# Three value steps of an image made two, with three probability buffers, a new step order and six expert slots

## What was changed

`pv0` now takes the first two groups of heads and `pv2` the third; `pv1` is gone. The probabilities have a buffer for each of the three groups. To make room, `SLOTS_B`, the number of slots in the expert stage, goes from eight to six (the input tile keeps eight, as the corner patches lie in it). The steps of every engine stand in a new order: in the first half of TensorE's list `zt` stands alone between two pairs of score units, `com1` and `qbT` together, and in the second half `norm` stands between two units of one pair. Some steps lag further behind (`rank:-6` and `scatter:-6` in place of -4), and the loads run further ahead.

```diff
--- before.py
+++ after.py
@@ -50,7 +50,7 @@
 H_SLOTS = 8
 X_SLOTS = 4
 TURN = 8
-SLOTS_B = 8
+SLOTS_B = 6
 NOWHERE = 1 << 20
 WP = 112
 WC = 4 * D + 2
@@ -62,16 +62,16 @@
 
 
 
-PE_ORDER = ("s0:0 s1:0 pv2:-1 s2:0 s3:0 qaT:1 qbT:1 patch0:4 s4:0 s5:0 norm:-1 patch1:4 s6:0 s7:0 attnT:-2 zt:4 "
-            "s8:0 s9:0 pv0:0 s10:0 s11:0 patch2:4 s12:0 s13:0 pv1:0 s0:1 s1:1 pv2:0 s2:1 s3:1 com0:-2 com1:-2 "
-            "s4:1 s5:1 qbT:2 qaT:2 attnT:-1 s6:1 s7:1 pv0:1 s8:1 s9:1 com1:-1 rank:-4 norm:0 s10:1 s11:1 pv1:1 "
-            "s12:1 s13:1 com0:-1").split()
-ACT_ORDER = ("s0:0 s1:0 copy:-1 s2:0 s3:0 cos:2 s4:0 s5:0 s6:0 s7:0 s8:0 s9:0 s10:0 s11:0 s12:0 s13:0 s0:1 s1:1 "
+PE_ORDER = ("attnT:-3 norm:-2 rank:-6 s0:0 s1:0 pv2:-1 s2:0 s3:0 com1:-3 qbT:1 s4:0 s5:0 com0:-3 attnT:-2 s6:0 "
+            "s7:0 patch0:4 s8:0 s9:0 patch1:4 qaT:1 s10:0 s11:0 pv0:0 s12:0 s13:0 zt:4 s0:1 s1:1 pv2:0 s2:1 s3:1 "
+            "patch2:4 s4:1 s5:1 com0:-2 s6:1 norm:-1 s7:1 com1:-2 s8:1 s9:1 qaT:2 qbT:2 s10:1 s11:1 pv0:1 s12:1 "
+            "s13:1").split()
+ACT_ORDER = ("s0:0 s1:0 s2:0 s3:0 s4:0 s5:0 s6:0 s7:0 copy:-1 s8:0 s9:0 cos:2 s10:0 s11:0 s12:0 s13:0 s0:1 s1:1 "
             "s2:1 s3:1 copy:0 s4:1 s5:1 s6:1 s7:1 s8:1 s9:1 s10:1 s11:1 s12:1 s13:1").split()
-DVE_ORDER = ("angle:3 ln2:-3 qaT:1 norm:-1 qbT:1 qv:2 qb:2 embedA:4 qa:2 qv:3 qb:3 attnT:-2 ln1:4 embedB:4 ln1:5 "
-            "choose:-4 com0:-2 com1:-2 qbT:2 attnT:-1 qaT:2 qa:3 ln2:-2 com1:-1 rank:-4 norm:0 angle:4 com0:-1").split()
-POOL_ORDER = ("rstd2:-4 rstd1:4 scatter:-4 scatter:-3").split()
-SP_ORDER = ("vrest:0 loadA:4 tscore:0 texts:4 vrest:1 loadB:4").split()
+DVE_ORDER = ("qaT:0 qbT:0 attnT:-3 ln2:-4 norm:-2 rank:-6 qbT:1 com1:-3 com0:-3 angle:2 angle:3 attnT:-2 ln2:-3 "
+            "qaT:1 qv:2 qb:2 qa:2 embedA:4 ln1:4 qv:3 qb:3 embedB:4 com0:-2 qa:3 norm:-1 choose:-4 com1:-2 ln1:5").split()
+POOL_ORDER = ("rstd1:2 rstd2:-4 scatter:-6 scatter:-5").split()
+SP_ORDER = ("tscore:2 texts:4 loadA:6 vrest:1 loadB:6 vrest:2").split()
 JOBS = ("patchA", "patchB", "norm", "attnT", "qaT", "qbT", "com0", "com1", "rank")
 JOB_OF = {"patch0": "patchA", "patch2": "patchB"}
 
@@ -287,7 +287,7 @@
         q_b = sb("q_b", [128, 2, NT * NH, 4, DK], f16)
         qa_T = sb("qa_T", [128, 2, NG, TK], f16)
         qb_T = sb("qb_T", [128, 2, NG, TK], f16)
-        probs = sb("probs", [128, 2, HG, 2, T])
+        probs = sb("probs", [128, NG, HG, 2, T])
         probs_rest = sb("probs_rest", [128, 2, HG, T])
         o_T = sb("o_T", [128, 2, 128 * NT])
         recip = sb("recip", [128, NT * HG, NG])
@@ -317,7 +317,7 @@
         ends = sb("ends", [1, NE])
         gaps = sb("gaps", [1, NE])
 
-        in_sb = sb("in_sb", [128, SLOTS_B, TJ, ROW])
+        in_sb = sb("in_sb", [128, max(SLOTS_B, 8), TJ, ROW])
         w_sb = sb("w_sb", [128, SLOTS_B, WC])
         x2_sb = sb("x2_sb", [128, 2, TJ, D])
         turned = sb("turned", [96, 2, 2, TB])
@@ -599,18 +599,18 @@
                 src = pair_ps[u % 2]
                 if u < 2:
                     if u == 0 and img.back(2).exists:
-                        act.wait_ge(pv_done, img.n(NG, 1 - 2 * NG))
+                        act.wait_ge(pv_done, img.n(2, -3))
                     out_, src = probs_rest[0:32 * NG, img.two, 2 * u:2 * u + 2], src[0:32 * NG, :, 0:T]
                 else:
                     j, r = divmod(u - 2, HG)
                     c = r % 2
-                    if r == 0 and (img.back(1).exists or j >= 2):
-                        act.wait_ge(pv_done, img.n(NG, j - 1))
-                    out_, src = probs[:, (img.base + j) % 2, r - c:r - c + 2, c, :], src[:, :, 0:T]
+                    if r == 0 and img.back(1).exists:
+                        act.wait_ge(pv_done, img.n(2, 0 if j == NG - 1 else -1))
+                    out_, src = probs[:, j, r - c:r - c + 2, c, :], src[:, :, 0:T]
                 act.activation(out_, src, ACT.Exp, scale=DK ** -0.5).then_inc(exp_done, 1)
 
             def read_pv(img):
-                act.wait_ge(pv_done, img.n(NG, NG))
+                act.wait_ge(pv_done, img.n(2, 2))
                 if img.back(2).exists:
                     act.wait_ge(done["norm"], img.n(1, -1))
                 act.copy(o_T[:, img.two, 0:T], pv_bank[:, 0:T]).then_inc(pv_read, 1)
@@ -1022,22 +1022,23 @@
                                         start=True, stop=True)
                 ins.then_inc(scores_done, 1)
 
-            def pv(img, j):
-                pe.wait_ge(exp_done, img.n(UNITS, 2 + HG * (j + 1)))
-                half = (img.base + j) % 2
-                if j == 0:
+            def pv(img, step):
+                groups = (0, 1) if step == 0 else (2,)
+                pe.wait_ge(exp_done, img.n(UNITS, 2 + HG * (groups[-1] + 1)))
+                if step == 0:
                     if img.back(1).exists:
                         pe.wait_ge(pv_read, img.n(1))
                     pe.wait_ge(v_moved[img.slot], img.in_slot(16 * NG, 16 * NG))
                     for c in range(HG):
                         pe.matmul(pv_bank[32 * c:32 * c + 32, 0:T], v_rest[0:32 * NG, img.slot, c, :],
                                   probs_rest[0:32 * NG, img.two, c, :], start=True, stop=False)
-                for t in range(2):
-                    values = v[:, img.slot, t].rearrange("p h x -> p (h x)")
-                    for c in range(HG):
-                        at = 32 * (HG * j + c) - VW * j
-                        ins = pe.matmul(pv_bank[32 * c:32 * c + 32, 0:T], values[:, at:at + 32], probs[:, half, c, t, :],
-                                        start=False, stop=j == NG - 1 and t == 1)
+                for j in groups:
+                    for t in range(2):
+                        values = v[:, img.slot, t].rearrange("p h x -> p (h x)")
+                        for c in range(HG):
+                            at = 32 * (HG * j + c) - VW * j
+                            ins = pe.matmul(pv_bank[32 * c:32 * c + 32, 0:T], values[:, at:at + 32], probs[:, j, c, t, :],
+                                            start=False, stop=j == NG - 1 and t == 1)
                 ins.then_inc(pv_done, 1)
 
             def norm(img, p):
```

## What the kernel has to compute

```python
h = concat([patches(x) @ W.T + b + pos, txt], axis=1)          # [128, 273, 192]
q = (cos(layernorm(h)[..., :96]) * cos(theta))                 # 12 heads of 8
probs = softmax(q @ q.T / sqrt(8))                             # [128, 12, 273, 273]
h = h + (probs @ q) @ W_combine.T
z = layernorm(h)
e = argmax(z @ router_w + router_b)                            # one of 4 experts
h = h + gelu(z @ w1[e] + b1[e]) @ w2[e] + b2[e]
```

## Baseline

| | |
|---|---|
| time, median of 3 runs | 2317.34 us |
| time of the profiled execution | 2314.62 us |
| its span | 2312.9 us |
| TensorE busy (matmul) | 2176.1 us, 94% |
| VectorE, ScalarE, GpSimd busy | 73%, 60%, 44% |
| window 200 to 1700 us (attention): TensorE busy, granted clock | 1473.80 of 1500 us, 0.99 |
| the same window: ScalarE, VectorE busy | 1135.83, 1203.96 us |
| window 1740 to 1800 us (between the stages): TensorE busy | 21.73 of 60 us |
| window 1800 to 2300 us (experts): TensorE busy, share of DMA | 488.15 of 500 us, 0.68 |

### Profiler output for the unedited kernel

The page is one execution under the profiler, slowest core; times in us unless marked ns, Lnnn a source line. Parts: engine busy times, 40 slices in busy tenths (PEclk is TensorE's granted clock), DMA queues, the critical chain, the costliest instruction groups (busy, mean ns, idle before and its releaser), DMA issues.

```text
span 2312.9 us, 66317 instructions
## 1 busy us (share of the span) xinstructions
PE 2176.1 (94%) x21772; PEld 1535.5 (66%) x21772; DVE 1683.1 (73%) x5803; ACT 1390.0 (60%) x2394; POOL 1008.2 (44%) x1456
## 2 busy tenths in 40 slices
PE   4899999999999999999999999999994699999997
PEld 4666666666666666666666666666652588888886
DVE  1588887877878787878778787878874466666664
ACT  0477777777777777777777777777773122222221
POOL 3023443334433343433343333433335466666665
PEclk9899999999999999999999999999997799999999
DMA  3222222222222222222222222223210577776674
GB/s 112 59 73 69 71 80 72 79 67 72 72 74 83 68 69 71 79 81 69 68 77 72 78 74 68 72 72 88 69 26 31 180 218 213 212 219 213 212 217 131
DMA packets 165681, 233.02 MB, mean 101 GB/s; under 512 B 70368, under 2 KB 115357, under 8 KB 165360
## 3 DMA queue, kind: packets, MB, share of 16 engines
q1 hardware_dynamic: 130992, 173.11, 26.1%
q0 software_dynamic: 34368, 55.99, 7.3%
HBM read 171.65 MB, written 56.91 MB: 99 GB/s over the span
## 4 chain that ended last, share of the span: by engine, by line
PE 67%; issue 15%; POOL 13%; DVE 3%; ACT 1%; POOLq 0%; SPq 0%; DMA 0%; DVEq 0%; ACTq 0%
PE job_bank L971 16%; PE pv_bank L1039 16%; PE pair_ps L1021 11%; POOL out L578 9%; PE job_bank L1063 7%; PE job_bank L996 5%; PE pv_bank L1033 3%; PE job_bank L1047 2%; PE pair_ps L1013 2%; PE job_bank L1056 2%; POOL gate L576 2%; PE job_bank L984 1%; POOL sorted_rows L559 1%; DVE normed L727 1%; ACT probs L610 0%
## 5 line engine op out<-in xcount | busy, mean ns | idle before, releaser
L610 ACT ACTIVATE probs<-pair_ps 128x546 f32<-128x546 f32 x1536 | 878.4, 625 | 322.2 <-PE pair_ps L1021 310.2
L971 PE MATMUL job_bank<-w_patch_sb,x_sb 128*128 128x196 f32 x2304 | 441.1, 343 | 10.3 <-DVE h L691 6.2
L559 POOL DMA_INDIRECT sorted_rows<-rows,place x384 | 394.2, 1027 | 104.5 <-issue 104.5
L1039 PE MATMUL pv_bank<-probs,w_sb 128*32 128x273 f32 x6144 | 434.5, 400 | 0.2 <-ACT probs L610 0.2
L971 PEld LDWEIGHTS job_bank<-w_patch_sb,x_sb 128*128 128x128 f32 x2304 | 392.3, 197 | 24.7 <-issue 18.4
L631 ACT ACTIVATE hidden<-pair_ps,w_sb 96x256 f32<-96x256 f32 x280 | 116.4, 465 | 424.8 <-PE pair_ps L1123 424.8
L1021 PE MATMUL pair_ps<-qb_T,qa_T 32*128 32x273 f16 x3072 | 333.6, 283 | 24.7 <-ACT probs_rest L610 18.7
L578 POOL DMA_INDIRECT out<-o_sb,in_sb x280 | 279.1, 997 | 110.8 <-issue 110.8
L1021 PEld LDWEIGHTS pair_ps<-qb_T,qa_T 32*128 32x128 f16 x3072 | 109.5, 91 | 274.7 <-ACT probs L610 93.9
L1039 PEld LDWEIGHTS pv_bank<-probs,w_sb 128*32 128x32 f32 x6144 | 174.7, 110 | 144.0 <-issue 17.2
L1123 PE MATMUL pair_ps<-turned,w_sb 96*96 96x256 f32 x1120 | 266.4, 381 | 0.0
(11 more groups left out here) (153 smaller groups left out, 3099.7 us busy)
## 6 DMA issues: line engine op xcount, KB each, us to landing
x_sb<-pieces SPq DMA_DIRECT2D x192, 384.0 KB, 3.5
w_sb<-experts SPq DMA_DIRECT2D x140, 336.9 KB, 3.4
in_sb<-sorted_rows SPq DMA_DIRECT2D x140, 200.0 KB, 2.5
txt_T_sb<-txt_T SPq DMA_DIRECT2D x64, 115.5 KB, 2.1
h<-txt SPq DMA_DIRECT2D x128, 48.0 KB
v_rest<-w_sb SPq DMA_DIRECT2D x384, 2.1 KB
sorted_rows<-rows,place POOLq DMA_INDIRECT x384
out<-o_sb,in_sb POOLq DMA_INDIRECT x280
```

What stands on the lines that cost most here:

```text
L559: pool.indirect_dma_start(sorted_rows, bass.IndirectOffsetOnAxis(place[0:n, s, t:t + 1], 0), rows[0:n, s, t, :], None).then_inc(scattered[ ...
L610: act.activation(out_, src, ACT.Exp, scale=DK ** -0.5).then_inc(exp_done, 1)
L971: ins = pe.matmul(bank[:, at:at + E4], x_sb[:, q % X_SLOTS, k], w_patch_sb[:, k, :], start=k == 0, stop=k == KP - 1)
L1039: ins = pe.matmul(pv_bank[32 * c:32 * c + 32, 0:T], values[:, at:at + 32], probs[:, half, c, t, :], start=False, stop=j == NG - 1 and t == 1)
```

## Expected

The prediction took TensorE, busy in 1473.80 of 1500 us, to bound the attention stage. It summed 2317 - 6 (breaks) + 16 (ScalarE waits) + 6 (between stages) = 2333 us, range 2290 to 2360 us.

## On the chip

Change in run time: +7.2%.

The changed kernel took 2485.51 us (2474.24 to 2490.57) against 2317.8 us: ratio 1.0717, with a 95% interval of 1.0679 to 1.0756. It is 168 us slower, far outside the range.

The account below looks back on a forecast made before the run.

Parts of the forecast that it names:

- the six slots of the expert stage: Expert stage: six slots should still cover a fetch and a scatter at 3.5 us a tile; nothing added.
- a tile comes back from GpSimd well before its slot is wanted: Expert stage: the reason given why six slots still cover a fetch and a scatter, so nothing was added.
- Waits for ScalarE behind a short stretch: Attention stage: TensorE waits some 0.45 us a period where `zt` stands alone, 29 us, partly hidden; 16 us taken.
- The merged value step as a saving of 6 us: Attention stage: about one break between kinds of work saved per period, 64 x 0.1 = 6 us.
- the prediction's terms for this part: Value steps and orders: 6 us saved on breaks, 16 us of ScalarE waits, 6 us more between the stages.
- The stretch between the stages: Between attention and expert stages: longer lags put one more pair behind the last scores, an estimated 6 us more.
- The way to a faster kernel, by the loop turn: Turn of other engines' loops: hiding the 1.49 us ScalarE wait and slower patch step returns 35 us, about 2280 us.
- some risk of a few us: Expert stage: the only allowance made for six slots in place of eight, with nothing added to the sum.

## Looking back

### Why the prediction was wrong

**The main cause of the outcome is the six slots of the expert stage, which the sum had at nothing.** With eight slots cut to six in the kernel before and nothing else changed, it took 2430.2 us, +114 of the 168 us. The step that failed was "a tile comes back from GpSimd well before its slot is wanted": it gave no sum of how long a slot is in use. A slot holds its tile from the fetch on, the tile's scatter comes three tiles behind its fetch, and the scatter's landing must be waited for before the next fetch even starts. So a slot is in use for three tiles of pipeline plus a way (from the normalisation of a tile on VectorE: the scatter of the tile three before, its landing, the fetch, its landing). With four slots this way sets the pace alone, and a tile took 11.33 us. With six slots the trace has 12.9 us for it, as the mean of 100 tiles.

At the old pace of 3.48 us a tile a slot's use is 3 x 3.48 + 12.9 = 23.3 us. Eight slots give 8 x 3.48 = 27.8 us, six give 20.9 us, which is too little, so the way sets the pace: 12.9 / 3 = 4.3 us a tile. The way at four slots alone would have given 11.33 / 3 = 3.8 us; 4.31 us were measured. VectorE waited 154 of 400 us for fetches. Most of what the way is longer with six slots than with four lies between the end of the scatter's last issue and the fetch that waits for it, 3.8 us against 2.9 us; why, no run shows.

The slack could have been read in the trace of the kernel before: a tile was taken 7.0 us after the issue of its weights, where 3.4 us were enough with six slots. The 3.6 us between them are one slot's worth, and the change took two. On the landing, the Trainium skill, page "DMA: Bandwidth & Descriptors", section "Anatomy of one DMA", puts about 2 us of fixed time on a DMA issued by GpSimd, most of it until the write is confirmed, with HBM the heaviest target. The trace agrees in kind: with four slots the fetch that waited for the scatter started 2.95 us after the scatter's last issue ended.

**Waits for ScalarE behind a short stretch: right, and then halved without a row for it.** Where only the text scores stand between two pairs of score units, TensorE was to wait for the exponentials. The prediction took 0.45 us a period for this, 29 us in all, and halved it to 16 us because other lags might absorb it. Nothing absorbed it. With the exponentials taken of 137 of the 273 columns in both kernels, the difference between the orders in a plain period (one without a turn of the other engines' loops) fell from 0.82 to 0.37 us, so the waits were 0.45 us. The whole time fell by 44 us in the new order and by 14 to 18 us in the old one, so the waits cost 26 to 30 us more in the new one.

**The merged value step as a saving of 6 us: wrong in sign for the order as a whole.** The step itself saves more than was said: 1.96 us for the two groups in place of 1.04 and 1.06, about 0.29 us a period with two images. But the steps around it had to be spread over the stretches that its going left thin, and a step that stands alone or ahead of score units costs more: a transpose step takes 0.53 us ahead of score units and 0.45 us ahead of another transpose step, and `norm` between two units of one pair makes one more break. With the exponentials cut short, the list of TensorE is 0.37 us longer in a plain period, which would be 24 us over 64. With the value steps and orders alone (eight slots) the kernel took 2365.9 us, +50 us, where the prediction's terms for this part made +16.

**The stretch between the stages: the size came.** 6 us more were said, without a working, and 5.6 us came (37.7 against 32.1 us from the last rank step to the first expert product).

**The way to a faster kernel, by the loop turn: it didn't come.** The prediction's best case had the new order hide a wait of TensorE for ScalarE at each turn of the other engines' loops. The wait of 1.49 us did go, but TensorE then waited 1.56 us for VectorE's copy of `qa_T` there. Over 48 periods the mean is 0.9 us above the plain one in the old order and 0.8 us in the new.

The range failed because all its width was given to the attention stage, where the prediction was off by 34 us, and "some risk of a few us" to a resource whose slack had never been added up.

### What to carry to other kernels

Before taking slots from a ring, add up how long one slot is in use: the lag in steps times the pace, plus every landing on the way, both the output's and the refill's; compare it with slots times pace. That the fetching queue waits for a slot says little; how long before its use a fetch is issued, against how long it takes to land, says how many slots can go. Where an engine must be fed at a steady rate through two banks, every stretch between two feeds needs at least the feed's own time of work; joining two steps saves a break and leaves the others thin, so cost the whole list and not the joined step. When a step is moved, see what it was covering: here one long value step hid ScalarE's 3.4 us of cosines and table loads.

### What the runs showed of the hardware

- A change of ScalarE's function took 1.28 us, and the cosines 0.78 us between two such loads, so that no exponential ran for 3.38 us (523.63 to 527.01 us, in the new order with three value steps). The Trainium skill, page "ScalarE: Activation LUTs", section "What ACT_TABLE_LOAD costs", has 1283 ns for the load and adds 1380 ns of draining. The first figure agrees; the second doesn't show here, where the cosines start 0.01 us after the load ends.
- One stall of TensorE of 1.56 us in otherwise full work was followed by a low clock: from 1016 to 1027 us the granted clock of the changed kernel was 0.53, near the lower of the two levels (1.2 GHz), though TensorE was busy through all 11 us. From 1027 us it was 1.00 again. After a stall of 1.64 us at 475 us of the same kernel the granted clock from 475 to 486 us was 1.00, and after one of 1.57 us at 582 us it was 0.84 up to 593 us. The distance of the rank steps over such a turn was 30.5, 26.2 and 27.4 us.
- A wait of up to 0.2 us between score units isn't marked as idle time in the view of TensorE; it lengthens the distance of starts (0.34 to 0.57 us) and the modelled end moves with it. TensorE was shown busy for 1473.80 and 1475.97 of 1500 us in the two kernels, while the second did 3% less in that time (16375 against 16855 matmul instructions).
- The same scatter (two issues of 128 rows) was slower to land where tiles followed faster: the fetch that waits for it started 2.9 us after its last issue ended at 11.33 us a tile (share of the DMA engines 0.21), and 3.8 us after at 4.31 us a tile (share 0.55). No run separates the load from other causes.
